# Products of zeros on TensorE ahead of x, another order of the front, and two weight remainders on other engines

### What does this kernel compute?

```
xn = layernorm(x)
# attention: a gated linear recurrence over the tokens, 16 heads of 16
q, k, v = xn @ Wq, xn @ Wk, xn @ Wv            # rope on q and k, then elu + 1
beta    = clip(sigmoid(xn @ Wg + bg), 0.8, 0.9995)
S = S * beta_t + outer(k_t, v_t);  z = z * beta_t + k_t
y_t = (q_t S) / (q_t . z + 1e-6)
attn = y @ Wo + bo
# experts: product keys, the top 8 of 512
routing = (xn @ W_q) . keys;  indices, scores = top8(top8 x top8)
ew      = silu(xn . down_embed[indices]) * softmax(scores)
experts = ew . up_embed[indices]
mlp     = (silu(xn @ gate_w) * (xn @ up_w)) @ down_w
out     = x + attn + mlp + experts
```

### What does the change do?

TensorE multiplies zeros five times before its first wait for data: VectorE clears a buffer first, and the result goes to a bank that is written again later. The front's order on TensorE and its banks are new, as are the orders of VectorE and ScalarE in the front. The remainder of the values' weights (`vr_lo`) moves from VectorE to GpSimd, that of the first gate weights (`split_weights` 0) from GpSimd to VectorE. The output weights, output bias, up embedding and down weights are loaded earlier among the gate and up weights. The long list and its tables have new numbers, and the seven banks serve 16 places of it instead of two.

```diff
--- before.py
+++ after.py
@@ -47,27 +47,28 @@
 HI, LO = 0, 1
 PASSES = ((HI, HI), (HI, LO), (LO, HI))
 
-FRONT_TEXT = "x0 x1 k0 k1 x2 x3 v0 v1 x4 x5 x6 k2 x7 v2 v3 v4 v5 v6 v7"
-FRONT_BANKS = "0 1 2 3 4 5 6 7 0 1 2 3 4 5 6 7 0 1 2"
-ORDER_TEXT = """r0 r1 t0 g0 t1 k3 u0 g1 u1 h0 h1 g2 u2 u3 g3 u4 g4 g5 h2 g6 k4 k5 h3 u5 u6 g7 u7 k6 d0 d1 d2 g8 d3 u8 g9 g10 p0
-u9 u10 p1 g11 o0 g12 k7 u11 p2 u12 p3 o1 g13 h4 h5 g14 u13 g15 u14 o2 u15 h6 h7 o3 p4 d4 d5 p5 o4 d6 p6 o5 p7 d7 o6 o7"""
+FRONT_TEXT = "x0 x1 k0 x2 x3 k1 x4 x5 v0 v1 k2 v2 v3 x6 x7 v4 v5 v6 v7"
+FRONT_BANKS = "7 4 1 2 0 3 1 7 4 5 2 3 1 3 7 6 2 1 7"
+WARM = 5
+ORDER_TEXT = """r0 r1 t0 g0 t1 u0 g1 k3 u1 g2 h0 h1 u2 u3 g3 g4 u4 g5 h2 g6 u5 k4 h3 g7 k5 u6 u7 k6 d0 d1 p0 o0 d2 p1 g8 g9 p2
+d3 u8 g10 o1 u9 g11 u10 g12 u11 u12 g13 k7 o2 u13 p3 h4 h5 g14 h6 h7 u14 g15 u15 o3 p4 d4 d5 p5 o4 o5 p6 p7 d6 d7 o6 o7"""
 KINDS = {"k": "qk", "h": "h", "g": "gate", "u": "up", "r": "queries", "t": "routing", "p": "pT", "d": "down", "o": "last", "x": "xT", "v": "v"}
 ORDER = [(KINDS[w[0]], int(w[1:])) for w in ORDER_TEXT.split()]
 FRONT = [(KINDS[w[0]], int(w[1:])) for w in FRONT_TEXT.split()]
 BLOCKS = ((0,), (1,), (2, 3))
 BLOCK_OF = {T: b for b, Ts in enumerate(BLOCKS) for T in Ts}
-Z_AT = (8, 14, 21, 25, 30, 45, 50, 59)
-T_AT = (16, 19, 25, 30, 37, 49, 56, 64)
-S_AT = (17, 22, 27, 32, 38, 52, 60, 65)
-M_AT = (18, 23, 28, 33, 38, 53, 60, 66)
-Y_AT = (19, 25, 29, 35, 48, 55, 64, 68)
-U_AT = (17, 19, 27, 32, 38, 48, 52, 65)
-V_AT = (18, 19, 28, 33, 40, 48, 55, 65)
-D_AT = (6, 12, 21, 27, 33, 40, 51, 59)
-W_AT = (12, 18, 23, 28, 34, 46, 53, 61)
-MANY_BANKS = 2
-AT = dict(best0=2, best1=7, best_at0=5, best_at1=10, best_pairs=10, mark_pairs=12, indices=13, match_x=19, sums=19, rank_y=(14, 25, 30, 42), prob_mask=(24, 28, 31, 37, 40, 54, 56, 57), pair_sums=5, exponents=5, weigh=17, count_x=18, scale_xw=20, prob=(30, 32, 34, 38, 44, 54, 59, 61), bias=(19, 27, 58, 69), window=13, gate_decay=2, beta_T=4, scan=3, decay_T=5, dec=6, keep=6, scale0=1, scale1=10, gu2_hi=2, gu3_hi=9, gu2_lo=4, gu3_lo=10, feature3=14)
-LAG = dict(rope=3, mlp=0, feat=4)
+Z_AT = (8, 14, 22, 26, 31, 44, 50, 59)
+T_AT = (16, 19, 25, 30, 37, 50, 58, 63)
+S_AT = (17, 23, 27, 32, 38, 52, 59, 67)
+M_AT = (18, 23, 28, 32, 39, 53, 59, 68)
+Y_AT = (19, 25, 29, 38, 50, 57, 67, 69)
+U_AT = (17, 19, 27, 35, 38, 48, 52, 61)
+V_AT = (18, 19, 28, 37, 41, 49, 58, 62)
+D_AT = (7, 15, 21, 27, 32, 41, 52, 60)
+W_AT = (13, 18, 23, 28, 34, 48, 54, 62)
+MANY_BANKS = 16
+AT = dict(best0=4, best1=5, best_at0=4, best_at1=10, best_pairs=9, mark_pairs=9, indices=10, match_x=19, sums=19, rank_y=(14, 25, 36, 40), prob_mask=(22, 26, 28, 38, 39, 52, 54, 55), pair_sums=7, exponents=12, weigh=16, count_x=19, scale_xw=27, prob=(30, 31, 32, 34, 40, 51, 53, 62), bias=(21, 30, 60, 67), window=13, gate_decay=1, beta_T=3, scan=1, decay_T=5, dec=4, keep=4, scale0=2, scale1=7, gu2_hi=4, gu3_hi=10, gu2_lo=1, gu3_lo=13, feature3=13)
+LAG = dict(rope=2, mlp=0, feat=4)
 
 
 def bank_table():
@@ -249,7 +250,7 @@
         ident = con("ident")
 
         names = """x0_in x1_in x2_in x3_in ident_in rope_in kept_in headrows_in qk_in vr_in gu0_in gu1_in gu2_in gu3_in de_in down_in
-            bg_in bo_in ue_in wo_in x_again0 x_again1 x_again2 x_again3 v_zero ones_ready eps_ready stat_ready aggr_ready
+            bg_in bo_in ue_in wo_in x_again0 x_again1 x_again2 x_again3 v_zero ones_ready eps_ready warm_ready stat_ready aggr_ready
             std_ready spare_done rstd_ready shift_ready xn0 xn1 xn2 xn3 xn4 xn5 xn6 xn7 x_plain0 x_plain1 xnT_done xnT_hi xnT_lo qk_w_hi qk_w_lo vr_w_hi vr_w_lo gu0_hi gu1_hi gu2_hi gu3_hi gu0_lo gu1_lo gu2_lo gu3_lo
             qr_done qrT_ready route_done route_ready z_ready zb_ready zexp_ready zden_ready zrec_ready beta_ready
             betaT_done decT_ready dec_done dec_ready rdec_ready endcol_ready enddec_ready qk_done v_done v_ready
@@ -358,15 +359,15 @@
             x_in(3)
             sp.dma_start(early[:, b:N_EARLY], w_vr).then_inc(S["vr_in"], 16)
             sp.dma_start(de_sb.rearrange("p k n -> p (k n)"), w_de).then_inc(S["de_in"], 16)
+            sp.dma_start(wo[:].rearrange("p k n -> p (k n)"), w_o).then_inc(S["wo_in"], 16)
+            sp.dma_start(bo_sb[:], bo.rearrange("(a n) -> a n", a=1).broadcast_to([P, HID])).then_inc(S["bo_in"], 16)
             gate_up_in(0)
+            sp.dma_start(headrows, consts[:, n_rope:n_const]).then_inc(S["headrows_in"], 16)
+            sp.dma_start(ue[:].rearrange("p e n -> p (e n)"), w_ue).then_inc(S["ue_in"], 16)
             gate_up_in(1)
-            sp.dma_start(headrows, consts[:, n_rope:n_const]).then_inc(S["headrows_in"], 16)
+            sp.dma_start(down[:].rearrange("p m n -> p (m n)"), w_down).then_inc(S["down_in"], 16)
             gate_up_in(2)
             gate_up_in(3)
-            sp.dma_start(down[:].rearrange("p m n -> p (m n)"), w_down).then_inc(S["down_in"], 16)
-            sp.dma_start(ue[:].rearrange("p e n -> p (e n)"), w_ue).then_inc(S["ue_in"], 16)
-            sp.dma_start(wo[:].rearrange("p k n -> p (k n)"), w_o).then_inc(S["wo_in"], 16)
-            sp.dma_start(bo_sb[:], bo.rearrange("(a n) -> a n", a=1).broadcast_to([P, HID])).then_inc(S["bo_in"], 16)
 
             for n in range(len(ORDER)):
                 for T in chunks(S_AT, n):
@@ -483,9 +484,9 @@
                 g.tensor_tensor(fin[:, 2 * T:2 * T + 2], fin[:, 2 * T:2 * T + 2], bo_sb[:].unsqueeze(1).broadcast_to([P, 2, HID]), ALU.add).then_inc(S["xb_ready"], 1)
 
             weights_hi()
+            vr_lo(pool, g)
             rotate(0)
             rotate(1)
-            split_weights(pool, g, 0)
             rotate(2)
             for n, (kind, i) in enumerate(ORDER):
                 if n == AT["pair_sums"]:
@@ -632,29 +633,29 @@
             plain_x(0)
             xnT_hi(0)
             root(1)
+            normalise(2)
+            root(2)
+            xnT_hi(1)
             early_hi()
-            normalise(2)
-            xnT_hi(1)
-            root(2)
-            load_exp()
+            normalise(4)
             xnT_hi(2)
-            normalise(4)
             xnT_hi(3)
-            deT_hi()
             normalise(6)
             xnT_hi(4)
+            deT_hi()
+            load_exp()
             weights_hi(0)
+            xnT_hi(5)
             copy_v(0)
-            xnT_hi(5)
             features(0)
             copy_v(1)
+            copy_v(2)
             xnT_hi(6)
-            copy_v(2)
             xnT_hi(7)
+            copy_v(3)
             features(1)
-            copy_v(3)
+            weights_hi(1)
             copy_v(4)
-            weights_hi(1)
             copy_v(5)
             copy_v(6)
             features(2)
@@ -707,6 +708,12 @@
                         i += 1
                 return mm
 
+            def warm_up():
+
+                pe.wait_ge(S["warm_ready"], 1)
+                for i in range(WARM):
+                    t_.matmul(bank[7][:, 0:2 * P], ropeA[:, 0, 0:P], ropeA[:, 0, 0:2 * P], start=True, stop=True)
+
             def transpose_xn(g):
                 pe.wait_ge(S[f"xn{g}"], 1)
                 wait_place_free(pe, "xT", g)
@@ -901,6 +908,7 @@
                     mm = t_.matmul(o, coef[:, g % 2, e, :], ue[:, e, :], start=False, stop=e == EC - 1)
                 mm.then_inc(S["fin_done"], 1)
 
+            warm_up()
             pe.wait_ge(S["ident_in"], 16)
             for kind, i in FRONT:
                 if kind == "xT":
@@ -1196,40 +1204,41 @@
                     dve.wait_ge(S["xnT_done"], g - 1)
                 v.tensor_scalar(xn[:, g % 2, :], x_sb[:, g, :], mv[:, g, 0:1], rstd[:, g:g + 1], ALU.subtract, ALU.mult).then_inc(S[f"xn{g}"], 1)
 
+            v.memset(ropeA[:, 0, 0:2 * P], 0.0).then_inc(S["warm_ready"], 1)
             moments(0)
             variances(0)
             scales(0)
+            normalise(1)
             normalise(0)
-            normalise(1)
             plain_x(1)
             moments(1)
             variances(1)
+            scales(1)
             moments(2)
-            scales(1)
-            early_lo(dve, v)
+            moments(3)
+            variances(2)
+            normalise(3)
+            scales(2)
             xnT_lo(0)
-            normalise(3)
-            moments(3)
-            xnT_lo(1)
-            variances(2)
-            vr_lo(dve, v)
-            scales(2)
             rope(0)
             normalise(5)
+            xnT_lo(1)
             rope(1)
+            early_lo(dve, v)
             xnT_lo(2)
             xnT_lo(3)
             normalise(7)
             xnT_lo(4)
-            embed_lo(dve, v)
             xnT_lo(5)
             rope(2)
+            embed_lo(dve, v)
             xnT_lo(6)
             xnT_lo(7)
+            split_weights(dve, v, 0)
             feature(0)
             feature(1)
+            split_weights(dve, v, 1)
             feature(2)
-            split_weights(dve, v, 1)
             for n, (kind, i) in enumerate(ORDER):
                 if n == AT["gate_decay"]:
```

### Where does the old version spend its time?

One profiled execution on the slowest core, in us unless ns is written; L12 is line 12 of the kernel. 1 busy time (PEld: TensorE's weight loads), 2 busy tenths in 40 slices (PEclk: granted clock), 3 DMA queues, 4 the chain that ended last, 5 costly groups with the idle time before them and its releaser, 6 DMA issues.

```text
span 177.8 us, 4833 instructions
## 1 busy us (share of the span) xinstructions
PE 165.0 (93%) x1934; PEld 133.8 (75%) x1934; DVE 119.7 (67%) x321; ACT 68.8 (39%) x147; POOL 72.5 (41%) x89
## 2 busy tenths in 40 slices
PE   0496999999799999999999999999999999999993
PEld 0245898888567877798887878888778889888982
DVE  0689968999999999989536576837378261234210
ACT  3249998448654269001291321068213200400100
POOL 6013940099335682299500860193155159000000
PEclk9999999999999999999999999999999999999999
DMA  5999700001003002020012000010200010000101
GB/s 180 316 392 422 315 6 2 0 0 29 0 0 92 6 4 90 4 88 4 0 33 59 4 6 0 0 33 0 82 10 4 0 63 0 0 4 0 63 0 59
DMA packets 4786, 10.54 MB, mean 59 GB/s; under 512 B 567, under 2 KB 1870, under 8 KB 4638
## 3 DMA queue, kind: packets, MB, share of 16 engines
q1 hardware_dynamic: 4478, 9.86, 15.3%
q0 software_dynamic: 144, 0.33, 0.8%
q10 hardware_dynamic: 144, 0.07, 0.2%
HBM read 9.19 MB, written 1.06 MB: 58 GB/s over the span
## 4 chain that ended last, share of the span: by engine, by line
PE 71%; DVE 15%; ACT 7%; issue 3%; DMA 2%; ACTq 0%; DVEq 0%
PE bank L706 27%; PE bank L887 16%; PE bank L901 8%; PE bank L898 4%; PE bank L869 4%; PE bank L826 3%; PE bank L861 2%; PE bank L878 2%; PE bank L805 2%; DMA work<-x 2%; DVE tops L1028 2%; DVE up_p L329 2%; PE bank L844 2%; PE bank L795 2%; DVE stats L951 2%
## 5 line engine op out<-in xcount | busy, mean ns | idle before, releaser
L887 PE MATMUL bank<-down,mid 128*128 128x256 f32 x128 | 29.0, 382 | 0.0
L887 PEld LDWEIGHTS bank<-down,mid 128*128 128x128 f32 x128 | 24.8, 197 | 2.5
L706 PE MATMUL bank<-xnT,up_p 128*128 128x512 f32 x96 | 25.4, 403 | 0.4 <-DVE mid L1103 0.4
L706 PE MATMUL bank<-xnT,gate_p 128*128 128x512 f32 x96 | 25.1, 398 | 0.6 <-DVE mid L1103 0.6
L706 PEld LDWEIGHTS bank<-xnT,gate_p 128*128 128x128 f32 x96 | 17.6, 188 | 4.4 <-issue 1.0
L706 PEld LDWEIGHTS bank<-xnT,up_p 128*128 128x128 f32 x96 | 17.4, 189 | 4.4 <-issue 1.0
L422 POOL TENSOR_TENSOR qz<-phi,zt 128x256 f32<-128x256 f32 x8 | 7.3, 906 | 30.5 <-DVE zt L1114 30.5
L601 ACT ACTIVATE sil<-bank 128x512 f32<-128x512 f32 x16 | 9.6, 597 | 21.7 <-PE bank L706 21.5
L706 PE MATMUL bank<-early_p,xnT 128*128 128x272 f32 (+1 forms) x84 | 15.9, 339 | 0.5 <-DVE early_p L339 0.5
L408 POOL TENSOR_TENSOR ropeA<-ropeA,phi 128x256 f32<-128x256 f32 x16 | 13.3, 854 | 7.3 <-DVE phi L986 7.3
L901 PE MATMUL bank<-ue,coef 128*128 128x256 f32 x64 | 15.1, 379 | 0.0
(11 more groups left out here) (145 smaller groups left out, 307.2 us busy)
## 6 DMA issues: line engine op xcount, KB each, us to landing
work<-x SPq DMA_DIRECT2D x4, 256.0 KB, 5.5
prob<-w_gu SPq DMA_DIRECT2D x2, 512.0 KB, 10.2
mid<-w_gu SPq DMA_DIRECT2D x2, 512.0 KB, 11.1
down<-w_down SPq DMA_DIRECT2D x1, 1024.0 KB, 13.4
phi<-x SPq DMA_DIRECT2D x4, 256.0 KB, 3.6
out<-phi SPq DMA_DIRECT2D x4, 256.0 KB, 2.7
carry<-carried SPq DMA_DIRECT2D x7, 128.0 KB, 3.2
early<-w_vr SPq DMA_DIRECT2D x1, 528.0 KB, 8.2
```

The lines of the kernel that those rows point to most:

```text
L706: mm = t_.matmul(out_, lhs(a), rhs(b), start=i == 0, stop=i == n - 1)
L887: mm = t_.matmul(place("down", g)[:, 0:HID], mid[:, m, group_cols(g, HT)], down[:, m, :], start=m == 0, stop=m == MC - 1)
```

### What were the times without the change?

| | before |
|---|---|
| median time, us | 180.01 |
| profiled execution: time / span, us | 179.75 / 177.8 |
| TensorE (PE) busy, us | 165.0 (93%) |
| VectorE (DVE) busy, us | 119.7 (67%) |
| ScalarE (ACT) busy, us | 68.8 (39%) |
| GpSimd (POOL) busy, us | 72.5 (41%) |

### What was expected?

TensorE, nearly gapless from about 16 to 177 us, was taken as the bound, its end set by how early its queue becomes dense and how seldom it waits. Sum: 180.0 - 2.1 - 0.5 = 177.4 us, range 175.8 to 179.8 us.

### What happened to the run time?

The kernel now needs 0.72% more time.

The kernel after takes 180.70 us (median of 20 runs, 179.82 to 183.5, of which the ratio leaves out the slow run at 183.5), the kernel before, timed beside it, 179.59 us (20 runs, 178.89 to 180.33). The ratio is 1.0072, 95% interval 1.0050 to 1.0093: about 0.7% slower. The profiled execution of after took 181.89 us, longer than its median, with a span of 179.7 us; part of what it shows in the front is not in every execution, as the experiments will tell.

What follows compares the result with a forecast made beforehand.

Steps and rivals of the forecast that it cites:

- the one from TensorE's start to the end of the kernel: TensorE has hardly a gap from about 16 to 177 us, so how early its queue becomes dense sets the end.
- About 2.1 us back from the fast pace: First query/key products of two tiles: zeros bring the fast pace before x arrives, recovering most of 2.1 us.
- The order shortens waits, 0.5 us net: Earlier normalisation of the last four tiles shortens the 1.1 us xn wait; mid-product waits (1.0 us) uncertain; 0.5 us net.
- Moving the weights' remainders is about a draw: GpSimd takes 800 columns of subtraction, VectorE gets back 1,024 columns of another weight: about a draw.
- The rival named: Late gate/up weights and fuller VectorE queue: TensorE waits 3 to 4 us in 25-60 us, near 181.2 us; slower 0.16.

### Why was the prediction wrong?

Forecast were 177.4 us and a gain of 2.6; measured were 180.70 against 179.59, a loss of 1.1 us. The step that failed is the one from TensorE's start to the end of the kernel: that what is won in the front reaches the end, with the rest of the change about neutral. What the list's own new order does to TensorE was not priced beyond its waits for data, and it holds the main cause of the loss: a stall of TensorE of 1.33 us, and with it taken out the kernel is as fast as the one before (ratio 1.0001), not 2.6 us faster.

- **Main cause: a stall of TensorE at a fixed point of its program.** The new tables put scores, outputs and a state update at one place of the list, 160 tiny products in a row, and TensorE stops for 1.33 us after 148 of them. The old front with the new list alone measured 181.17 us against 179.81, ratio 1.0072, the ratio of the whole change, and stalled for 1.78 us. Moving that one update behind the next gate products in the kernel after measured 179.58 us, ratio 1.0001, and the stall was gone. It follows exactly 1,078 recorded products with and without the ten of zeros, so it belongs to a point of the program and not to data. The products are counted as recorded, two to a float32 product. That TensorE ran out of fetched instructions is an inference and not shown: the trace names no releaser, and one packet of an instruction queue (15 packets, 0.25 MB, over the span) passes 0.6 to 1.1 us before the stall in the four kernels that have it; whose instructions it brings the trace does not say. The Trainium skill, Runtime: NRT & Kernel Launch, Instruction fetch mechanics, says that instructions come in blocks of 16 KiB which the sequencer fetches ahead, and that crossing a block is mostly hidden. The packets' size agrees (0.25 MB / 15); if the stall is such a crossing, this one was not hidden, 1.33 to 1.78 us.
- **"About 2.1 us back from the fast pace": the pace came, the time did not.** With the zeros alone the first two query/key tiles took 3.67 us in place of 5.56, 1.9 us. The list began 1.0 us earlier, 0.25 of it because x landed earlier; 1.2 us of the 1.9 became a longer wait for VectorE's weight remainder (0.48 us before, 1.70 with the zeros). The last addition ended 1.06 us earlier, but that kernel measured 179.84 against 179.50 us, not distinguishable; in its trace the output store's last wait was 2.9 us and not 1.7, which took the gain back. So the term of 2.1 us was nearly right at its place (1.9) and did not pass to the end. The zeros are also no sure thing: in two of the traces the first tile was slow again (3.53 and 3.75 us against 1.96).
- **"The order shortens waits, 0.5 us net": it did not.** The two waits it named did go, ScalarE's xn from 1.1 to 0.2 us and the mid products from 1.0 us to none, but three waits of 1.3 to 1.4 us for VectorE came in the front. There a slow first tile alone changed nothing. The queries' products began at 24.28 us with a slow first tile (3.53 us) and at 24.29 us with a fast one (1.96 us), in two kernels with that front; with the old front they began at 24.45, and with the old front and the zeros at 23.43. Counted from VectorE's first operation on x, that is 20.3, 20.7, 20.3 and 19.5 us. With both first tiles slow (3.75 and 2.62 us, in the kernel without the values' remainder) they began at 25.77 us. So the new order gave back what the zeros had won. With the new front and the old list the kernel measured 180.47 us against 179.50, 1 us slower without that stall: its last addition ended 0.45 us earlier, and again the store's last wait was 2.9 us.
- **"Moving the weights' remainders is about a draw": it depends on microtiming.** GpSimd's subtraction, 1.87 us, held VectorE's four-column operation for 1.71 us in the trace of after, and the list began at 26.10 us; with the same front in another kernel that operation started ahead of the subtraction, was held only by the end of GpSimd's rounding copy (0.56 us; 0.16 with GpSimd idle), and the list began at 24.29. The Trainium skill, SBUF — State Buffer, Who interferes with whom, says that a VectorE operation with two inputs in SBUF contends with a GpSimd operation that reads SBUF. The trace agrees, both ending at 13.6 us. Undoing the move was no cure: back on VectorE the subtraction gave 181.64 us.
- **The rival named was near in time and wrong in kind.** It had TensorE waiting for late weights and a full VectorE between 25 and 60 us, ending at 181.2. There the waits shrank, TensorE's idle time in 40 to 56 us going from 1.30 to 0.25 us.

Not settled: whether the stored output's longer last wait (both traces of kernels with the zeros and the old list) is systematic and why it is longer; why the parts do not add up (the new list with the old front lost 1.36 us, the new front with the old list 0.97, both together 1.1); and how often GpSimd holds up VectorE. Of the runs of after 12 took 179.82 to 180.89 us and seven 181.67 to 182.27, the profiled one among them, which fits an event that only some executions have; but without the values' remainder three of ten runs lay at 181.38 to 181.70 us too, so the subtraction is not shown to be that event.

### What carries over to other kernels?

A list of products that keeps every engine's data ready can still stall TensorE: look for waits without a releaser in the middle of a group of small products, and put long products between such groups. Before crediting a faster engine with its gain, look at what the next engine is doing when the work arrives; here VectorE was busy for 15.4 of the 16 us from 8 to 24 us in the trace of before. A short operation can be held for the rest of another engine's long one (1.71 us instead of 0.16), so when work moves to GpSimd, look at what VectorE does at that moment.

### What did the runs show of the hardware?

- A row of 160 tiny products with their weight loads stalled TensorE for 1.33, 1.37, 1.37 and 1.78 us in four kernels, after the same 1,078 products; with six long products ahead of the last 32 it did not.
- After the stall of 1.78 us the granted clock fell to 0.50 in 106 to 108 us, the 1.2 GHz level; after those of 1.33 and 1.37 us it stayed at 1.00. After 1.44 us of idle time behind the zeros it was 0.50 in 8 to 10 us. Behind 0.35 and 0.90 us of idle time the first tile ran fast (1.96 and 1.95 us), behind 0.66 us slowly (3.75 us). In that last trace, and in that of before, the granted clock reads 1.00 while the first tiles run slowly, so the column does not show every slow stretch.
- A VectorE operation on 128x4 took 0.16 us with GpSimd idle, 0.51 to 0.56 us when it began inside GpSimd's rounding copy of 128x800, and 1.71 us when it began 0.18 us after GpSimd's subtraction of 128x800; each time it was held it ended within 0.03 us of GpSimd's operation.
